# A decoder layer's expert FFN: up-projections in quarters, gelu over two PSUM banks, down-projections in halves

### Which function is being tuned?

```python
h = x @ Wm + bm
t = h.reshape(bs * L_ * H, HD)                       # H = 8, HD = 32
w = softmax(t @ expert_emb)                          # E = 16 experts
topw, topi = top_k(w, 2)
hmid = gelu(einsum('td,edi->tei', t, W1) + b1)       # I = 128 hidden per expert
eo = einsum('tei,eio->teo', hmid, W2) + b2
comb = (take(eo, topi) * topw).sum(axis=1)
out = comb.reshape(bs, L_, d) @ Wo + bo              # added to x
```

### Which lines change?

A block's up-projection becomes four matmuls of 32 output rows each (`rows`), all on the same moving tile. The four PSUM banks of `ps_u` become two tensors of two banks; a pair of blocks fills one, and a single gelu instruction of 128 x 1024 empties it. A group's downs are cut into two halves of 256 tokens, `part` 0 and 1. PE's order is now: a pair of ups, second half of the downs of group n-2, a pair of ups, first half of the downs of group n-1, then the other work as before. `act_out` has 16 places in place of 8, and the waits and counts follow.

```diff
--- before.py
+++ after.py
@@ -1318,7 +1318,7 @@
         fold = env.sb("fold", [P, HD])
         hx = env.sb("hx", [K1 + 3, HF, CH], F16)
         gb = env.sb("gb", [P, 2, G4, CH])
-        act_out = env.sb("act_out", [P, 8, CH])
+        act_out = env.sb("act_out", [P, 16, CH])
         pr = env.sb("pr", [P, 2, G4, CH])
         half = env.sb("half", [P, 2, CH])
         sums = env.sb("sums", [P, 8, CH])
@@ -1328,7 +1328,7 @@
         w1f = sums[0:K1, 0:E * I // CH].rearrange("p a (e i) -> p (a e) i", i=I)
 
         ps_f = env.psum("f")
-        ps_u = [env.psum(f"u{i}") for i in range(4)]
+        ps_u = [env.psum(f"u{i}", 2) for i in range(2)]
         ps_e = [env.psum(f"e{i}") for i in range(2)]
         ps_y = env.psum("y")
 
@@ -1357,8 +1357,8 @@
         hx_loaded = [env.sem(f"hx_loaded{h}") for h in range(HF)]
         gb_loaded = [env.sem(f"gb_loaded{i}") for i in range(2)]
         u_ps = env.sem("u_ps")
-        gelu_done = env.sem("gelu_done", 4)
-        e_ps = env.sem("e_ps", 2)
+        gelu_done = env.sem("gelu_done", 2)
+        e_ps = env.sem("e_ps", 4)
         pr_ready = env.sem("pr_ready", 8)
         half_ready = env.sem("half_ready")
         sum_ready = env.sem("sum_ready", 8)
@@ -1711,9 +1711,10 @@
                 act.dma_start(gates_t[:, bass.ds(CH * c, CH)], gT[:]).then_inc(gT_stored.sem, 16)
 
             def gelu(c, i):
-                act.wait_ge(u_ps.sem, u_ps.at(HIDDEN * c + i + 1))
-                act.wait_ge(e_ps.sem, e_ps.at(GROUPS * c + i // 4 - 1))
-                nc.scalar.activation(act_out[:, i % 8, :], ps_u[i % 4][:], ACT.Gelu,
+
+                act.wait_ge(u_ps.sem, u_ps.at(HIDDEN // 2 * c + i // 2 + 1))
+                act.wait_ge(e_ps.sem, e_ps.at(GROUPS * c + i // 4 - 3))
+                nc.scalar.activation(act_out[:, i % 16:i % 16 + 2, :], ps_u[i // 2 % 2][:], ACT.Gelu,
                                      scale=1.0 / (H_SCALE * W_SCALE)).then_inc(gelu_done.sem, 1)
 
             def body(c, first, more):
@@ -1721,7 +1722,7 @@
                     if first and n == 1:
                         evacuate_gates(0)
                         store_gates(0)
-                    for i in range(4 * n, 4 * n + 4):
+                    for i in range(4 * n, 4 * n + 4, 2):
                         gelu(c, i)
                         if more and i == 4 * 28:
                             store_gates(c + 1)
@@ -1803,18 +1804,27 @@
                 h, e = divmod(i, E)
                 if e == 0:
                     pe.wait_ge(hx_loaded[h].sem, 48 * (c + 1))
-                pe.wait_ge(gelu_done.sem, gelu_done.at(HIDDEN * c + i - 3))
-                pe.matmul(ps_u[i % 4][:], w1[:, e, :], hx[:, h, :], start=True, stop=True).then_inc(u_ps.sem, 1)
-
-            def down(c, n):
+                if i % 2 == 0:
+                    pe.wait_ge(gelu_done.sem, gelu_done.at(HIDDEN // 2 * c + i // 2 - 1))
+                for j in range(4):
+                    rows = slice(HD * j, HD * (j + 1))
+                    ins = pe.matmul(ps_u[i // 2 % 2][rows, i % 2, :], w1[:, e, rows], hx[:, h, :], start=True, stop=True,
+                                    skip_group_check=True)
+                if i % 2 == 1:
+                    ins.then_inc(u_ps.sem, 1)
+
+            def down(c, n, part):
 
                 g = n % G4
-                pe.wait_ge(gelu_done.sem, gelu_done.at(HIDDEN * c + 4 * n + 4))
-                pe.wait_ge(pr_ready.sem, pr_ready.at(GROUPS * c + n - 1))
+                cols = slice(CH // 2 * part, CH // 2 * (part + 1))
+                if part == 0:
+                    pe.wait_ge(gelu_done.sem, gelu_done.at(HIDDEN // 2 * c + 2 * n + 2))
+                    pe.wait_ge(pr_ready.sem, pr_ready.at(GROUPS * c + n - 1))
                 for j in range(4):
-                    ins = pe.matmul(ps_e[n % 2][HD * j:HD * (j + 1), :], w2[:, 4 * g + j, :],
-                                    act_out[:, (4 * n + j) % 8, :], start=True, stop=True, skip_group_check=True)
-                ins.then_inc(e_ps.sem, 1)
+                    ins = pe.matmul(ps_e[n % 2][HD * j:HD * (j + 1), cols], w2[:, 4 * g + j, :],
+                                    act_out[:, (4 * n + j) % 16, cols], start=True, stop=True, skip_group_check=True)
+                if part == 1:
+                    ins.then_inc(e_ps.sem, 1)
 
             def combine(c, q):
 
@@ -1837,12 +1847,14 @@
 
             def body(c, before, more):
                 for n in range(GROUPS):
-                    for i in range(4 * n, 4 * n + 4):
+                    for part in (1, 0):
+                        i, m = 4 * n + 2 * (1 - part), n - 1 - part
                         up(c, i)
-                    if n >= 1:
-                        down(c, n - 1)
-                    elif before:
-                        down(c - 1, GROUPS - 1)
+                        up(c, i + 1)
+                        if m >= 0:
+                            down(c, m, part)
+                        elif before:
+                            down(c - 1, GROUPS + m, part)
                     if not before and n == 0:
                         transpose_gates(0)
 
@@ -1880,7 +1892,9 @@
             with pe.Fori(1, CHUNKS - 1) as c:
                 body(c, True, True)
             body(CHUNKS - 1, True, False)
-            down(CHUNKS - 1, GROUPS - 1)
+            down(CHUNKS - 1, GROUPS - 2, 1)
+            for part in range(2):
+                down(CHUNKS - 1, GROUPS - 1, part)
             combine(CHUNKS - 1, 1)
             for n in range(2):
                 for t in range(2):
```

### Where does the old version spend its time?

How to read it: one execution, slowest core, us unless ns; L and a number is a source line. 1 busy time by engine, 2 the same in 40 slices (tenths; PEclk the granted TensorE clock), 3 DMA queues, 4 the chain that set the end, 5 groups by cost and what they waited for, 6 DMA issues and landing times. The chain is left out here.

```text
span 1919.3 us, 39018 instructions
## 1 busy us (share of the span) xinstructions
PE 1644.8 (86%) x11360; PEld 821.9 (43%) x11360; DVE 1236.7 (64%) x2586; ACT 1229.3 (64%) x2520; POOL 407.1 (21%) x326
## 2 busy tenths in 40 slices
PE   3687878877489999999999996498999999999997
PEld 2354544444245656565566554222323323232322
DVE  7566665655478888888888887335546363654633
ACT  1444444445356666666666664487888889888895
POOL 1222222221000000000000000033333433334343
PEclk8898898889799999999999999699999999999998
DMA  7101100110143322334222331355554555555562
GB/s 226 34 27 29 29 27 27 29 29 22 44 83 70 67 55 55 63 73 82 55 55 55 76 69 40 84 120 107 128 125 114 129 124 130 130 127 130 116 142 74
DMA packets 141977, 153.57 MB, mean 80 GB/s; under 512 B 23347, under 2 KB 90563, under 8 KB 141894
## 3 DMA queue, kind: packets, MB, share of 16 engines
q1 hardware_dynamic: 140742, 150.55, 34.3%
q10 hardware_dynamic: 1152, 2.10, 0.3%
HBM read 87.42 MB, written 10.50 MB: 51 GB/s over the span
## 5 line engine op out<-in xcount | busy, mean ns | idle before, releaser
L1716 ACT ACTIVATE p_act_out<-p_ps_u 128x512 f32<-128x512 f32 x1024 | 520.1, 612 | 70.6 <-PE p_ps_u L1807 67.6
L1594 DVE SCALAR_TENSOR_TENSOR p_pr<-p_ps_e,p_b2c,p_gb 128x512 f32<-128x512 f32 x256 | 189.5, 749 | 322.7 <-PE p_ps_e L1815 241.4
L1807 PE MATMUL p_ps_u<-p_hx,p_w 99*128 99x512 f16 x1024 | 281.0, 387 | 19.7 <-ACT p_act_out L1716 9.0
L1815 PE MATMUL p_ps_e<-p_act_out,p_w 128*32 128x512 f32 x2048 | 275.9, 611 | 21.4 <-DVE p_pr L1594 20.9
L1083 ACT ACTIVATE p_prob<-p_ps_s,p_nmax 128x512 f32<-128x512 f32 x256 | 175.7, 687 | 156.2 <-DVE p_nmax L942 155.4
L361 DVE TENSOR_REDUCE p_nm<-p_ps_s 128x4 bf16<-128x1024 f32 x128 | 157.5, 1230 | 156.9 <-PE p_ps_s L631 154.3
L1485 POOL TENSOR_TENSOR p_half<-p_pr 128x1024 f32<-128x1024 f32 x64 | 151.3, 2365 | 380.8 <-DVE p_pr L1594 376.7
L939 DVE TENSOR_REDUCE p_smax<-p_ps_s 128x1 f32<-128x512 f32 x256 | 175.9, 687 | 46.3 <-PE p_ps_s L1187 46.3
L514 ACT ACTIVATE p_prob<-p_ps_t 128x1024 f32<-128x1024 f32 x128 | 131.3, 1025 | 101.7 <-PE p_ps_t L660 101.1
L1807 PEld LDWEIGHTS p_ps_u<-p_hx,p_w 99*128 99x128 f16 x1024 | 91.6, 99 | 239.8 <-ACT p_act_out L1716 163.3
L1199 PE MATMUL p_ps_t<-ident,p_prob 128*128 128x128 f32 x1024 | 155.2, 274 | 21.8 <-DVE p_prob L951 19.4
(11 more groups left out here) (187 smaller groups left out, 2688.3 us busy)
## 6 DMA issues: line engine op xcount, KB each, us to landing
p_gb<-gates_t SPq DMA_DIRECT2D x256, 256.0 KB, 5.7
p_ks<-p_kp SPq DMA_DIRECT2D x128, 256.0 KB, 3.6
p_qs<-p_qp SPq DMA_DIRECT2D x128, 64.0 KB, 2.9
p_qs<-p_parts SPq DMA_DIRECT2D x192, 32.0 KB, 1.9
p_ks<-p_parts SPq DMA_DIRECT2D x192, 32.0 KB, 1.9
p_hx<-h_parts SPq DMA_DIRECT2D x192, 32.0 KB, 1.9
X<-in_x_dram SPq DMA_DIRECT2D x4, 1024.0 KB, 10.6
C<-in_ctx_dram SPq DMA_DIRECT2D x4, 1024.0 KB, 12.4
```

The source lines that it names most:

```text
L1594: nc.vector.scalar_tensor_tensor(pr[:, h % 2, g, :], ps_e[n % 2][:], b2c[:, g:g + 1], gb[:, h % 2, g, :], ALU.add, ALU.mult).then_inc(pr_r ...
L1716: nc.scalar.activation(act_out[:, i % 8, :], ps_u[i % 4][:], ACT.Gelu, scale=1.0 / (H_SCALE * W_SCALE)).then_inc(gelu_done.sem, 1)
L1807: pe.matmul(ps_u[i % 4][:], w1[:, e, :], hx[:, h, :], start=True, stop=True).then_inc(u_ps.sem, 1)
L1815: ins = pe.matmul(ps_e[n % 2][HD * j:HD * (j + 1), :], w2[:, 4 * g + j, :], act_out[:, (4 * n + j) % 8, :], start=True, stop=True, skip_gr ...
```

### How long did it take before?

| what | value |
|---|---|
| measured time, median of 3 runs | 1927.72 us (1919.93 to 1930.7) |
| profiled execution, its time and span | 1921.32 us, 1919.3 us |
| busy over the span: PE, DVE, ACT, POOL | 1644.8, 1236.7, 1229.3, 407.1 us |
| FFN stretch, 1280 to 1880 us: PE busy | 557.1 us of 600 |
| the same: ACT busy | 519.6 us of 600 |
| the same: DVE busy | 317.4 us of 600 |
| granted TensorE clock, 1380 to 1880 us | 1.00 |

### What did the forecast say?

In the FFN stage PE (groups with a projection) and ACT (groups without extra work) bind by turns. Savings of 31 us less 13 given back, stated as net 18 to 22 of 1927.7, gave 1906 us, range 1872 to 1945.

### What happened to the run time?

Run time went up by 1.4%.

The changed kernel took 1952.22 us (median of 4, 1946.43 to 1962.06) against 1926.84 us before: a ratio of 1.0141, 95% interval 1.009 to 1.0192. It is slower by 1.4%, where about 1% faster was forecast.

What follows compares the result with a forecast made beforehand.

Steps and rivals of the forecast that it cites:

- Gelu over two banks: FFN groups without extra work, where ACT binds: gelus over 1,024 columns take 1.84 us a group against 2.0, 0.16 saved.
- No change of shape between ups and downs: In FFN groups with extra work, PE no longer changes shape between ups and downs: 0.1 us saved, 20 groups a chunk.
- The given back: FFN downs wait for the gate two groups earlier with less slack: 0.5 us on 25 to 30 waits, 13 us lost.
- The strongest opposite: FFN ups' four f16 quarters stream one after another: 0.95 to 3.8 us a group, about 2,650 us; slower overall 0.24.

### Why was the prediction wrong?

It held that the kernel gets about 1% faster. It got 1.4% slower (1952.22 us for 1926.84).

**The main cause.** The change made or lengthened idle stretches of TensorE at two places in the middle chunks, and each of the two alone is enough to lose the gain. First, TensorE's loop over the chunks became too long to stay loaded: at each of the five jumps to a next turn TensorE stands idle for 2.8 to 3.4 us with nothing to wait for, 16.7 us with shorter ones between 1410 and 1820 us, where the kernel before had none, and 50 blocks of 16 KB of its code are loaded in that time in place of none. Second, with the downs halved a group's result is complete half a group later in TensorE's order, while the two additions on VectorE that finish the output stand at fixed places among the gates; TensorE's waits for them went from 0.5 and 0.8 us to 2.7 and 2.0 us a chunk. With TensorE's loop written out and those additions moved earlier among the gates (from behind gate 18 to 15 and 23 to 22), and everything else of the change kept, the kernel took 0.9913 of the time before (0.9886 to 0.994); with the loop alone written out 1.0136, with the additions alone moved 1.0077.

**The account of a turn.** A turn of the middle chunks grew from 83.6 to 90.6 us. TensorE's own waits between 1410 and 1820 us are 47.0 us over 4.5 turns after, 21.4 us over 4.9 turns before: 10.4 against 4.4 us a turn, 6.0 us more. The clock comes on top: behind every jump and some of the waits for the additions the granted clock showed the lower of its levels, 1.2 GHz, and TensorE's pieces took 0.85 in place of 0.44 us. The mean granted clock in the 410 us was 0.94, in the kernel before 1.00; as time at the lower level that is 12%, about 11 us of a turn, and by an estimate from these numbers it cost up to half of that, some 5 us. Waits and clock make 11 us; the turn grew by 7.0, so the shorter groups gave back about 4. With the additions alone moved the mean clock was 0.98, with the loop alone written out 0.95, with both 0.99, so much of the clock's part hangs on the late additions. And the part of the jump shows in the last middle turn, which has none behind it: it took 84.1 us, for 82.6 before.

**Why the two losses don't add.** With the loop written out, TensorE's idle with nothing to wait for fell to 2.5 us in these 410 us, but a wait came up a few groups behind: VectorE's wait for the gate rows of the next chunk, 28.5 us in place of 3.5, of which 7.6 us reached TensorE (39.8 and 6.4 us in the kernel before). The waits for the additions stayed, 20.9 us in 9 places. With the additions moved, the idle at the jump grew to as much as 7.1 us. Only without both did the turn fall to 81.1 us.

**Gelu over two banks: right.** The forecast took 1.84 us for a group without other work, in place of 2.0. Such a group measured 1.83 us in the changed kernel.

**No change of shape between ups and downs: the price right, the count wrong.** The forecast took one change of TensorE's shape as saved, 0.1 us, in each of the 20 groups of a chunk with other work. With a projection a group had two changes before, into the downs' 32 columns and out of them into the projection's 128; the whole ups behind the projection had its shape. With the ups in quarters the first of these went, and a new one came between projection and ups. So the group takes 2.48 us, where it took 2.49: the pieces step by 0.44 us, but the step out of the projection is 0.63 us, where it was 0.54. Only where the other work is itself in 32 columns, at the combination of the heads, the changes go: that group fell from 2.81 to 2.60 us.

**The given back: the wrong wait.** The forecast saw that the halves leave less slack behind the gates and priced it, 13 us, as waits of the downs for their gates. Those waits fell (weight loads from 21.7 to 7.6 us between 1380 and 1880 us, the matmuls behind them from 9.0 to 7.1). The same delay met the kernel elsewhere, at the output's two additions, for which TensorE already waited before (6.8 us in the 410 us), and which were left out of the sum without a reason; these waits rose to 18.8 us. With the downs made whole again, these waits were back at 0.5 and 0.7 us.

**The code: not in the sum.** The forecast counted the matmuls' time and put their number, and with it the loop's jump, at nothing; the number went from 11,360 to 16,480 records in the whole kernel. With the downs whole and the ups in quarters the kernel still loaded 41 blocks in the 410 us, stood idle for 21.2 us at and behind the jump, and took 1.0101 of the time before.

**The strongest opposite: not what happened.** If the f16 quarters ran one after another, the time was to be about 2,650 us. They stream side by side: eight of them step on after 0.44 us.

What stays open is the exact share of each of the two losses, since they cover one another, how much of the late gate rows comes from the late additions and how much from the traffic they meet, and what the change is worth by itself: the 0.9913 has both edits in it, and the kernel before was run with each alone (1.0029 with the loop written out, 1.0073 with the additions moved), not with both.

### What carries over to other kernels?

When an edit multiplies the instructions of an engine inside a loop, ask whether the loop's code still stays loaded: the count of code blocks in a stretch of the loop, and "issue" idle at its jump, show it. When an edit delays a result by half a step, follow that result to everything that stands behind it in another engine's fixed order, not only to the next user. And when one edit that takes a wait away brings nothing, try it together with the other suspect before the suspect is dropped: here 0.05% and 0.6% alone were 2.3% together.

### What was not expected of the hardware?

TensorE's loop in the kernel before loaded 4 blocks of 16 KB in its first turn and none in the five turns after; written out, its code is about 60 KB a turn. The changed kernel loaded 10 or 11 blocks, up to 180 KB, in every turn of its loop, where its code written out is 8 or 9 blocks a turn; with whole downs the loop loaded 8 or 9, some 144 KB, in every turn. ScalarE's loop in the kernel before loaded 24 blocks of 8 KB in 4.9 turns, some 40 KB a turn; with half the gelus, in the changed kernel, it loaded 3 in its first turn and none after. The page "Runtime: NRT & Kernel Launch" of the Trainium skill, section Instruction fetch mechanics, gives 128 KiB for TensorE's instruction memory and 32 KiB for most others. The sizes seen here lie on the two sides of these figures. The same section says that a taken branch to a target outside the current window of two pages must fetch the target before execution goes on. For TensorE's window the trace doesn't agree: it jumped back over four blocks without a fetch.

The price of a jump to code that isn't loaded is not fixed. It was 2.8 to 3.4 us in the changed kernel, up to 7.1 us with the additions moved, and for ScalarE up to 6.5 us in the kernel before with the additions moved, where its code block came 3.0 to 3.7 us after the engine's last work; in the unchanged kernel the same block came 0.5 us before it, and the engine showed no such idle (0.7 us in 410). So an edit that only moves two additions on another engine made a kernel 0.7% slower by way of code loading. The loads of gate rows moved with it; that they held the block up isn't shown.

Code in a straight line was loaded all the time (45 blocks in 410 us in the fastest version) and cost no visible idle there.
